# A third place for raw adjacency, a later load of the second head's V, and comparisons dealt out by head

### Which function is being tuned?

```python
xt = einsum('ni,hio->hno', x, W)                 # x 8192x256, 4 heads of 64
src = einsum('hnf,hf->hn', xt, a[:, :out_f])
dst = einsum('hnf,hf->hn', xt, a[:, out_f:])
e = leaky_relu(src[:, :, None] + dst[:, None, :], 0.2)
e = where(adj > 0, e, -inf)
h = einsum('hij,hjf->hif', softmax(e, axis=2), xt)
out = layernorm(x + h.transpose(1, 0, 2).reshape(n, 256))
```

### What was edited?

In the first half of the units (0 to 7) raw adjacency has three places instead of two; the third is the still unused upper half of `AT[:, 0]`. Four units are asked for at the start instead of three. In the first pass, ScalarE converts the first columns of units 1 to 7 instead of 1 to 11, VectorE those of 8 to 15. The second head's V is loaded from step 9 on, two groups a step, instead of from step 2, one a step. In the first chunk VectorE compares no block in head 0 (4 before) and 7 blocks in each of heads 1 to 3 (4 before). In the later chunks but the last, it compares 10, 9, 9 and 10 blocks in heads 0 to 3 (9, 10, 9, 10 before).

```diff
@@ -134,7 +134,7 @@
         lo_done = sem("lo_done")
         v_out = [sem(f"v_out{n}") for n in range(3)]
         v_in = [sem(f"v_in{g}") for g in range(NG)]
-        raw_in = [sem(f"raw_in{k}") for k in range(4)]
+        raw_in = [sem(f"raw_in{k}") for k in range(6)]
         first_done = sem("first_done")
         conv_done = sem("conv_done")
         merge_done = sem("merge_done")
@@ -194,9 +194,18 @@
         def bits(n):
             return nat[:, n].rearrange("p (w z t) -> p z t w", z=2, t=2)
 
+        def place(c, U):
+            return U % 3 if c == 0 and U < HALF else U % 2
+
+        def landings(c, U):
+            W = c * UN + U
+            return 16 * (W // 3 + 1 if W < HALF else W // 2)
+
+        def raw_at(n):
+            return raw[:, 2 * n:2 * n + 2] if n < 2 else AT[:, 0, HALF // 2:].bitcast(i32).rearrange("p (z t) w -> p z t w", t=2)
+
         def columns(U, plane):
-            k = U % 2 * 2
-            return raw[:, k:k + 2, :, plane * CW:(plane + 1) * CW].rearrange("p z t w -> p z t w")
+            return raw_at(place(0, U))[:, :, :, plane * CW:(plane + 1) * CW].rearrange("p z t w -> p z t w")
 
         def bits_of_both(U):
             return nat2[:, U % 2].rearrange("p v (z w t) -> p v z t w", z=2, t=2)
@@ -282,7 +291,7 @@
         def last_columns_with(g):
             return [1 + g // 2] if g % 2 == 1 and g < NG - 2 else []
 
-        BY_SCALAR = range(1, HALF + 4)
+        BY_SCALAR = range(1, HALF)
 
         def merged_with(g):
             return [g // 2] if g % 2 == 0 and g > 0 else []
@@ -315,18 +324,18 @@
 
         def scalar_blocks(g, h, first=False, last=False):
             if first:
-                return B - 1 if g % 4 == 3 else B
-            return B - g % 2 - (g in (7, 11)[:1 + h % 2]) if not last else B if g == 0 else B - 1
+                return B if h == 0 or g % 4 < 3 else B - 1 if g == NG - 1 else B - 2
+            return B - g % 2 - (g in (7, 11)[:1 + (h % 3 == 0)]) if not last else B if g == 0 else B - 1
 
 
 
         def compared(g, h, first, last):
             if first:
-                return h * NQ + (g + 1) // 4
+                return (h - 1) * NQ + (g + 1) // 4 if h else 0
             return h * (NG - 1) + g if last else h * HALF + (g + 1) // 2
 
         def compared_ahead(c):
-            return (c - 1) * H * HALF + H * NQ
+            return (c - 1) * H * HALF + (H - 1) * NQ
 
 
 
@@ -356,13 +365,13 @@
             sp.dma_start(aB, a.rearrange("(q h) n -> q h n", q=1).broadcast_to([P, H, 2 * O])).then_inc(a_in, 16)
 
             def load(c, U):
-                if c or U > 1:
-                    sp.wait_ge(conv_done, c * UN + U - 1)
-                    sp.wait_ge(first_done, min(UN, c * UN + U - 1))
+                ahead = 3 if c == 0 and U < HALF else 2
+                if c or U >= ahead:
+                    sp.wait_ge(conv_done, c * UN + U - ahead + 1)
+                    sp.wait_ge(first_done, min(UN, c * UN + U - ahead + 1))
                 for z in range(2):
-                    k = U % 2 * 2 + z
                     rows = adj_v[c, U // 2, U % 2, z] if c else adj_first[U // 2, U % 2, z]
-                    sp.dma_start(raw[:, k], rows).then_inc(raw_in[k], 16)
+                    sp.dma_start(raw_at(place(c, U))[:, z], rows).then_inc(raw_in[2 * place(c, U) + z], 16)
 
             def turn(c, U):
                 sp.wait_ge(merge_done, c * UN + U + 1)
@@ -384,7 +393,7 @@
             for g in range(NX, NG):
                 sp.wait_ge(xTp_done, g - NX + 1)
                 load_x(g)
-            for U in range(3):
+            for U in range(4):
                 load(0, U)
 
             for g in range(NG):
@@ -392,7 +401,10 @@
                 sp.dma_start(v_dram[:, g].rearrange("h p v -> p h v"),
                              Vst[stage(g)].rearrange("p h b v -> p h (b v)")).then_inc(v_out[stage(g)], 16)
                 for U in last_columns_with(g):
-                    load(0, U + 2)
+                    if U + 3 < HALF:
+                        load(0, U + 3)
+                    elif U + 2 >= HALF:
+                        load(0, U + 2)
                 if g == 6:
                     for n in range(NS):
                         sp.wait_ge(s_out[n], 16 * NG // NS)
@@ -422,7 +434,11 @@
                             ahead = (U + 2) // UN + 1
                             if ahead <= more:
                                 load(c + ahead, (U + 2) % UN)
-                        if not (first and z < 0) and not (more == 0 and h == H - 1 and g >= 2):
+                        if first and s < NG:
+                            for q in range(max(0, 2 * (s - 9)), max(0, 2 * (s - 8))):
+                                sp.wait_ge(sums_done, q + 5)
+                                load_V(1, q)
+                        elif not (more == 0 and h == H - 1 and g >= 2):
                             sp.wait_ge(sums_done, 4 * NG * c + z + 5)
                             load_V((z // NG + 1) % H, z % NG)
                         if g == 3 and h < H - 1:
@@ -560,8 +576,8 @@
 
             def first_columns(U):
                 act.wait_ge(ident_set, 4)
-                act.wait_ge(raw_in[U % 2 * 2], 16 * (U // 2) + 16)
-                act.wait_ge(raw_in[U % 2 * 2 + 1], 16 * (U // 2) + 16)
+                for z in range(2):
+                    act.wait_ge(raw_in[2 * place(0, U) + z], landings(0, U))
                 if U > 1:
                     act.wait_ge(tp_done, U - 1)
                 nc.scalar.activation(bits(U % 2).bitcast(i8), columns(U, 0), ACT.Sign,
@@ -678,8 +694,8 @@
 
             def raw_landed(c, U):
                 W = c * UN + U
-                dve.wait_ge(raw_in[U % 2 * 2], 16 * (W // 2) + 16)
-                dve.wait_ge(raw_in[U % 2 * 2 + 1], 16 * (W // 2) + 16)
+                for z in range(2):
+                    dve.wait_ge(raw_in[2 * place(c, U) + z], landings(c, U))
 
             def first_columns(U):
                 raw_landed(0, U)
```

### What does the profiler show before the change?

One profiled execution on the slowest core, in us unless ns is written; L12 is line 12 of the kernel. 1 busy time (PEld: TensorE's weight loads), 2 busy tenths in 40 slices (PEclk: granted clock), 3 DMA queues, 4 the chain that ended last, 5 costly groups with the idle time before them and its releaser, 6 DMA issues.

```text
span 2058.8 us, 74726 instructions
## 1 busy us (share of the span) xinstructions
PE 1973.2 (96%) x33296; PEld 1945.9 (95%) x33296; DVE 1960.8 (95%) x2074; ACT 1968.6 (96%) x1982; POOL 186.2 (9%) x180
## 2 busy tenths in 40 slices
PE   7777999999999999999999999999999999999997
PEld 5567999999999999999999999999999999999997
DVE  3988999999999999999999999999999999999888
ACT  4699999999999999999999999999999999999996
POOL 0200100000020001000010000001010101101000
PEclk9989999999999999999999999999999999999999
DMA  8999999988888988889888979889888898734311
GB/s 299 355 392 368 284 281 271 268 250 254 237 261 230 284 240 237 250 251 281 244 247 255 260 231 267 243 248 276 256 244 232 264 266 236 221 91 129 86 54 43
DMA packets 289934, 498.59 MB, mean 242 GB/s; under 512 B 133008, under 2 KB 142224, under 8 KB 289616
## 3 DMA queue, kind: packets, MB, share of 16 engines
q1 hardware_dynamic: 285408, 477.96, 77.9%
q0 software_dynamic: 4080, 15.73, 2.1%
q10 hardware_dynamic: 128, 0.13, 0.0%
HBM read 438.83 MB, written 25.56 MB: 226 GB/s over the span
## 4 chain that ended last, share of the span: by engine, by line
ACT 58%; PE 16%; DVE 15%; issue 6%; DMA 3%; SPq 0%; DVEq 0%; POOL 0%; ACTq 0%; POOLq 0%
ACT big L553 55%; PE acc L1067 15%; DVE big L795 5%; DVE big L789 5%; DMA raw<-in_adj_dram 2%; ACT big L606 1%; DMA v_parts<-big 1%; ACT big L612 1%; DVE big L776 1%; PE acc L997 0%; DVE big L769 0%; DMA AT<-in_x_dram 0%; DVE AT L762 0%; DVE big L767 0%; PE acc L1007 0%
## 5 line engine op out<-in xcount | busy, mean ns | idle before, releaser
L1067 PE MATMUL acc<-big 128*128 128x130 f16 x32576 | 1866.8, 220 | 41.7 <-DVE big L795 24.0
L1067 PEld LDWEIGHTS acc<-big 128*128 128x128 fp8e4 x32576 | 1857.6, 98 | 51.1 <-issue 50.2
L553 ACT ACTIVATE big<-big,d_all 128x1024 int8<-128x1024 f32 x1744 | 1834.5, 1151 | 13.2 <-PE acc L1067 13.2
L789 DVE SCALAR_TENSOR_TENSOR big<-big,AT 128x1024 uint32<-128x1024 uint32 x512 | 622.0, 1215 | 35.2 <-ACT big L553 32.4
L795 DVE SCALAR_TENSOR_TENSOR big<-AT,big 128x1024 uint32<-128x1024 uint32 x512 | 622.6, 1216 | 2.7
L705 DVE TENSOR_SCALAR big<-raw 128x4096 uint8<-128x4096 int32 x112 | 257.1, 2296 | 0.0
L776 DVE TENSOR_SCALAR big<-big,d_all 128x1024 uint8<-128x1024 f32 x304 | 223.4, 744 | 0.0
L497 POOL TENSOR_TENSOR wden<-big,ab 128x16 f32<-128x16 f32 x31 | 71.3, 2300 | 833.5 <-DVE big L816 822.3
L712 DVE SCALAR_TENSOR_TENSOR big<-big 128x512 uint32<-128x512 uint32 x112 | 76.3, 681 | 0.0
L1027 PE MATMUL acc<-big 128*128 128x256 f32 x256 | 60.6, 398 | 1.1 <-DVE AT L762 1.1
L606 ACT ACTIVATE big<-acc 128x390 f32<-128x390 f32 (+1 forms) x96 | 43.7, 455 | 17.4 <-PE acc L1108 10.6
(11 more groups left out here) (70 smaller groups left out, 394.6 us busy)
## 6 DMA issues: line engine op xcount, KB each, us to landing
raw<-in_adj_dram SPq DMA_DIRECT2D x256, 1024.0 KB, 8.2
big<-v_parts SPq DMA_DIRECT2D x512, 260.0 KB, 7.2
v_parts<-big SPq DMA_DIRECT2D x16, 1040.0 KB, 9.1
big<-s_rows SPq DMA_DIRECT2D x32, 512.0 KB, 7.3
AT<-in_x_dram SPq DMA_DIRECT2D x16, 512.0 KB, 8.9
big<-in_x_dram POOLq DMA_DIRECT2D x8, 1024.0 KB, 6.5
out_dram<-big POOLq DMA_DIRECT2D x7, 1024.0 KB, 10.7
AT<-big SPq DMA_TRANSPOSE x112, 6.4
```

The costliest lines, as they stand in the source:

```text
L553: return nc.scalar.activation(sgn[:, g % NB, :, b, :], sq[:, h % 2], ACT.Sign, bias=dflat[:, r:r + 1], scale=-1.0)
L789: nc.vector.scalar_tensor_tensor(out=word(sgn, g % NB), in0=word(sgn, g % NB), scalar=EDGE[g % 2], in1=edges(c, g), op0=ALU.bitwise_and, o ...
L1067: return nc.tensor.matmul(acc[:, k, o:o + 2 * VO], m[:, g % NB, t // 2, b, t % 2 * P:(t % 2 + 1) * P], Vr[:, v:v + 2 * VO], start=opens, s ...
```

### How long did it take before?

| | us |
|---|---|
| median of three runs (2059.9 to 2061.34) | 2060.19 |
| the profiled execution's own time | 2060.66 |
| its span | 2058.8 |
| TensorE busy in the span (96%) | 1973.2 |
| VectorE busy (95%) | 1960.8 |
| ScalarE busy (96%) | 1968.6 |
| TensorE / VectorE / ScalarE busy of 30.00, 150 to 180 us | 18.64 / 18.71 / 26.35 |
| the same of 70.00, 250 to 320 us | 65.49 / 65.06 / 70.00 |
| the same of 250.00, 390 to 640 us | 246.02 / 249.40 / 248.86 |

### Did it help?

Faster: a run takes 0.81% less time than it did.

The kernel takes 2044.12 us (median of five runs, 2042.59 to 2045.24) against 2060.57 us for the kernel before on the same chip: a ratio of 0.9919, 95% interval 0.9906 to 0.9933. That is 16.4 us less.

What follows compares the result with a forecast made beforehand. It took raw-unit waits to limit the first pass and ScalarE's pace heads 1 to 3, with VectorE and TensorE close. 8 + 5 + 1 = 14 us off 2060.2 gave 2046 us, range 2036 to 2058.

Steps and rivals of the forecast that it cites:

- First pass: First pass of the first chunk: third raw place, later V and moved conversions make it 8 us shorter.
- the other half of the term: First pass: ScalarE, losing four conversions and gaining four signs, does about 6 us less; little more than 2 us shows.
- VectorE is nearly gapless after 157 us: First pass: VectorE has almost no idle time after 157 us, takes four conversions and sheds four comparisons.
- Heads 1 to 3: First chunk: nine signs less take 9.4 us off ScalarE, nine comparisons put 6.8 us onto VectorE; about 5 us come off.
- the feared way to a slower kernel: First pass and heads 1 to 3: VectorE becomes the limit and stalls TensorE, costing about 5 us, 2065 us; slower 0.06.
- Swap in the later chunks: Later chunks: swapping ten and nine comparisons between heads 0 and 1 relieves ScalarE where it also normalises; 1 us in all.
- The prologue "stays": Prologue, before the first pass: it is VectorE's and stays, with no gain counted.

### Why was the prediction right in the sum and wrong in its terms?

The main cause of the 16.4 us is the dealing of comparisons between ScalarE and VectorE by head: a block of a mask is made either by a sign on ScalarE or by a comparison on VectorE. In two places the dealing was run alone: three more comparisons in each of heads 1 to 3 of the first chunk took 8.0 us off (5.6 to 10.7 by the interval), and ten, nine, nine, ten in place of nine, ten, nine, ten in the later chunks took 6.9 us off (4.3 to 9.9). All that touches the first pass together took 2.4 us off (1.0 to 4.5). The prediction said 14 us in all, which is near, but its terms were 8 for the first pass, 5 for heads 1 to 3 and 1 for the later chunks. That the sum came out is luck: a term that was 5.6 us too large stood beside two that were 3.0 and 5.9 us too small.

- **First pass: 8 us expected, 2.4 us measured. This step failed.** It said that the third place for raw adjacency and the later load of the second head's V would bring most of VectorE's 7.37 us wait for a raw unit (unit 10, 2 MB of adjacency) back, say 6. The wait was still 5.44 us, and the unit was read 1.5 us earlier, counted from the first matmul of the sums. The third place serves units 0 to 7 only; unit 10's load still has to wait until unit 8's place is free, 11.8 us after the first matmul, and it still stands in SyncE's queue behind the last V store and went out after 16.5 us. Even that order is not what decides: with all late V loads put behind the raw loads, the load went out 4.6 us earlier and the unit was read 1.7 us earlier, in a stretch in which the DMA engines were full (share 1.04 from 130 to 165 us in both), and the first pass took 95.0 us as with the whole change. What was saved of transfers fell between 90 and 130 us instead (share 1.04 before, 0.94 after), where VectorE had little to win (busy 38.8 of 40 us before).
- **What the first pass did give came from the other half of the term**, four conversions moved from ScalarE to VectorE, of which it said that little more than 2 us would show. Putting the four conversions back on ScalarE lengthened the first pass by 4.2 us (99.25 in place of 95.04 us from the first matmul on; 3.0 against the longest of three more executions with the conversions on VectorE, 96.24), and the kernel took 2048.05 us in place of 2044.12. So the forecast that ScalarE's relief would show was right in kind, but not its premise that VectorE is nearly gapless after 157 us. In the kernel before, VectorE was busy 30.7 of the 35 us from 165 to 200 us (33.5 after the change), and its longest wait there was for one of these conversions, in the merge (L716) of a unit's bits, which needs ScalarE's conversion (L567):

```profile
170.73 0.69 DVE L716 SCALAR_TENSOR_TENSOR nat<-nat 128x512 uint32<-128x512 uint32 x1 [2.35 <-ACT nat L567]
```

  With the conversions put back the first pass was no shorter than before (98.25 us there). Those lengths differ by up to 1.4 us between executions whose first pass is the same (98.25, 98.79 and 99.60), so no sign is given to what the third place, the late V and the four comparisons less are worth together: it is not distinguished from nothing within some 1.4 us. They were not run one by one.
- **Heads 1 to 3: 5 us expected, 8.0 measured.** The mechanism was right: ScalarE set these passes, nine signs of 1.05 us less relieved it, and VectorE took nine comparisons of 0.75 us. The size was too small, since VectorE had 10.4 us of waits on ScalarE's signs to put the 6.8 us into; busy 166.9 of the 180 us from 210 to 390 before, it was busy 177.8 with this dealing alone, and its waits on signs fell to 0.4 us. It came close to being the limit: of the 5.0 us that TensorE was still idle in that stretch, 4.3 ended on VectorE's masks. But that is less than the 8.5 us before (6.9 of them on VectorE's masks), so the feared way to a slower kernel, VectorE stalling TensorE there, did not happen. The Trainium skill, "Perfetto Trace Analysis", section "Optimizing Scalar/DVE Operations", says that work which either engine can do may be moved off VectorE where that is saturated. The trace shows the other direction: VectorE's idle time was waiting for ScalarE, and there moving work onto it gained 8.0 us.
- **Swap in the later chunks: 1 us in all expected, 6.9 measured. This term was mis-sized.** The reason was named rightly, ScalarE relieved in a head that also normalises, but 1 us was counted in all where about that much comes back in every chunk. From the trace of the kernel before:

```profile
932.89 54.19 ACT L553 ACTIVATE big<-big,d_all 128x1024 int8<-128x1024 f32 x52
```

  That is 1.04 us for a sign. In head 0 of chunks 2 to 6 ScalarE has 55 signs, four normalisations of some 0.5 us and three corrections (short copies between two passes) of some 0.4 us, an estimated 55 x 1.04 + 2.0 + 1.1 = 60.3 us, in head 1 54 signs and the corrections, 57.3 us; head 3, which has four normalisations too, already had 54 signs. An undisturbed pass takes 58.4 us. So head 0 was too long and head 1 had room, and one sign moved from the first to the second saves about 1 us in a chunk. The times from one pass's first correction to the next pass's bear it out: in chunk 2 heads 0 to 3 took 60.18, 57.82, 58.72 and 59.15 us before, with 0.54 and 0.40 us in which ScalarE waited for TensorE at the ends of heads 1 and 2; with the swap alone they took 59.13, 58.20, 58.21 and 59.13 us, and these waits were gone. The trace of the swap alone gained 1.3 us in each of five chunks.
- **The prologue "stays": it holds for its work.** In the profiled execution the first matmul of the sums came 2.4 us later, at 132.37 in place of 129.95 us, but the same came 1.2 us later in a run whose prologue was not changed at all, and 1.2 us earlier in one with the changed prologue. So it can't be put down to the change.

### What carries over to other kernels?

When three engines are each 95% busy, a sum over a chunk hides the pass in which one of them is too long: count each engine's work per pass, side work included, deal the movable pieces evenly against the pace of the engine whose work is fixed, and multiply what a pass gains by its repeats. An earlier issue or one more buffer for a transfer is worth little in a stretch in which the DMA engines are already full: look at the DMA share of the stretch before counting the wait as won. Here 4.6 us earlier in the queue were worth 1.7 us at the reader and nothing in the pass; the third place was not run alone.

### What did the runs show of the hardware?

TensorE's granted clock in the prologue differed between executions of the same instructions. The stretch 50 to 90 us of the kernel before (columns: TensorE, weight loads, VectorE, ScalarE, GpSimd busy with counts, granted clock, DMA share, GB/s):

```profile
50.00:90.00 40.00, 27.93 (x125) 23.25 (x123) 39.98 (x37) 26.68 (x24) 8.04 (x15) 0.96 0.90 326
```

The same stretch of the kernel with the later chunks' dealing alone, whose prologue is unchanged:

```profile
50.00:90.00 40.00, 30.79 (x125) 25.29 (x123) 38.74 (x36) 25.63 (x24) 7.94 (x14) 0.87 0.90 327
```

A mean between 0.5 and 1 is a mixture of the two levels, 1.2 and 2.4 GHz. TensorE was busy only about 28 to 31 of 40 us in this stretch, with projections that come in groups. Where the lower level lasted longer, VectorE, with 0.96 almost without a gap in it (39.98 of 40 us), waited for projections: up to 145 us none with 0.96, 1.5 us in two waits with 0.87, and 3.3 us in three waits with 0.83, in the execution of the whole change. In the last two the first matmul of the sums came 1.2 and 2.4 us later than in the kernel before, and 1.0 us earlier in an execution with 0.96 and the changed prologue. So the start of a profiled execution goes with the clock, and the two profiles' difference in the first pass has to be read from the first matmul on.
